# One-core latent attention and mixture-of-experts block: pair 0's weights first in the opening on two load queues, and the attention run-out interleaved with the first feed-forward batch

## The chip, the cores and the metric

One core of a Trainium2 chip runs the whole program. The metric is the device time of one execution in microseconds (us). Five engines work side by side, each with its own in-order list of instructions: TensorE (PE in the profile, its weight loads PEld), VectorE (DVE), ScalarE (ACT), GpSimd (POOL) and SyncE (SP), which here only issues transfers. They wait for one another by semaphores.

## What is computed

A layer over x of 8 batches x 512 rows x 256 columns: x = layernorm(x + attention(x)), then x = layernorm(x + feed_forward(x)).

```
q  = (x @ wq_a + b) @ wq_b + b          # rank 64, 16 heads of 128 + 64 (rotated)
kv = (x @ wkv_a + b)[:, :64] @ wkv_b + b   # rank 64, 16 heads of 128 (key) + 128 (value)
scores = (q_nope . k_nope + rope(q_pe) . rope(k_pe)) / sqrt(128)
out = softmax(scores) @ v @ wo + b
...
gate = x @ Wg + bg                       # 8 columns, the best 6 kept
w = softmax(gate over the kept)[:, :6]
h = silu(x @ Wgate_n + bgate_n) * (x @ Wup_n + bup_n)      # 6 routed experts of 128
y = sum_n w_n * (h_n @ Wdown_n + bdown_n) + silu(x @ Ws_up + b) @ Ws_down + b   # 2 shared units
```

## The kernel before

The key weights are absorbed: for each head the product of its no-position query weights and its key weights (wqn, wkn; 64 x 64) goes into the query weights wq_split, so that scores come straight from the 64-wide latents. Most operands are split in a high and a low half (fp32r), and a product is three matmuls: high x high, high x low, low x high. ACT makes the high halves by a cast, DVE or POOL the low halves by a subtraction.

**Attention** runs over 64 items (8 batches x 8 pairs of heads). The function `walk` runs `step` once per item on each engine, as a pipeline: in the step of item S its scores, row maxima and exponentials are made in four blocks (k = 0 to 3), the query of the next item Q is projected, and older items are carried on: R (its inverse sums), T (`values_of`), U (scaling, high and low half), O (`project`, into z_bank) and N. The probabilities are turned in 32 x 32 blocks by DVE (`turn_block`) and regrouped by 16 transfers per item on SP's queue (`regroup`), which also spreads the inverse sums (inv_dram, inv_b). When the last item's scores are done, items 4 to 7 of the last batch are still in the pipeline; what carries them to the end is the run-out.

**The opening**: SP issues all loads, beginning with the absorbed weights of all heads (wqn, wkn, b_qn), wq_raw, b_q, then w_a, x_t, rope and the rest. TensorE makes the absorbed products of all 16 heads (L416) and their bias (L422), the two projections of batch 0 (`latent`, L430), then the three query products of item 0 (`query`, L448). ACT copies the absorbed products into wq_raw (L719, L720) and casts all of it (L723); DVE subtracts all of it (L896), then takes the latents, the keys (`key_low`, L919) and v_next (L925), and then step 0's first row maximum (L994).

**The run-out and the feed-forward**: after the walk SP waits for item 6's regrouped transfers, loads the shared and routed weights into the arena (L378, L379), regroups item 7, and loads w_out and sel (L382, L384). TensorE turns batch 0's rows (`turn`), projects items 4 and 5, routes batch 0 (`route`, L595), does items 6 and 7, and then waits for z_set, that is, for DVE's `residual`, before `ff_batch(0)` begins. A `ff_batch` has 8 units: two shared (one product each, into banks 0 and 1), six routed (two products each, the second into banks 2 and 3, L617 to L619). ACT makes the bias and the tanh of each unit (L849, L852), DVE the gating, ACT the high half of the hidden rows (L839), POOL the low half (L1254), and `down_unit` accumulates into z_bank, two or three units later. Between units 1 and 2 the rows of the next batch are turned (L587) and routed; its transfer (L394, L403) comes from x1_scratch, into which the attention's result has been stored. POOL's `normalise_rows` (L1196 to L1199) ends each batch.

## Time and profile before

| | |
|---|---|
| median of 3 runs (lowest, highest) | 1271.43 us (1269.91, 1273.34) |
| profiled execution, its span | 1272.29 us, 1270.5 us |
| PE busy | 1173.9 us, 92% of the span |
| DVE, ACT, POOL busy | 80%, 55%, 54% |
| mean granted TensorE clock | 0.975 of 2.4 GHz |
| opening, up to item 0's first row maximum | 37.97 us |
| last scores of the attention to unit 2 of the first feed-forward batch | 910.20 to 972.08 us |
| one feed-forward batch in the loop | 36.66 us |

Shares of busy time are means over stages with different limits, and a busy PE isn't PE at its peak, since matmuls are pipelined. A granted clock of 1.00 is 2.4 GHz, of 0.50 it is 1.2 GHz. Times in a trace are counted from the first instruction; what the execution takes beyond the span (1.79 us) lies around it.

### The profile page before, as it was taken

How to read it: one execution, taken by the hardware profiler on the slowest of the kernel's cores; microseconds unless marked ns; L12 is line 12 of the kernel's file. 1: busy time of each engine (PE TensorE's matmuls, PEld its weight loads, DVE VectorE, ACT ScalarE, POOL GpSimd, SP SyncE). 2: the span in 40 equal slices, each digit the busy share in tenths (PEclk: the TensorE clock that was granted, in tenths of full speed). 3: DMA queues.
4: the chain of work that ended last, by engine and by line, in shares of the span. 5: the costliest groups of instructions: out<-in, count | busy, mean ns of one | idle time of the engine just before them, and what ended most of it. 6: DMA issues, size and time to landing. Idle time of an engine off the chain costs nothing.

```text
span 1270.5 us, 18841 instructions
## 1 busy us (share of the span) xinstructions
PE 1173.9 (92%) x5680; PEld 799.8 (63%) x5680; DVE 1020.7 (80%) x1382; ACT 696.1 (55%) x1582; POOL 692.0 (54%) x510
## 2 busy tenths in 40 slices
PE   6889999999999999999999999999767999999995
PEld 4655565556556556556655655656436888888885
DVE  2689999899899989989998998999634666766664
ACT  2466565565656566566666666665433545445552
POOL 1355566665756666575666557657414344444354
PEclk8899999999999999999999999999977999999998
DMA  6178687778868777787887788688861011111010
GB/s 261 28 189 188 147 200 184 191 183 199 197 164 203 188 183 182 193 200 170 200 191 181 175 199 201 166 191 190 201 179 67 17 47 36 50 50 35 31 34 34
DMA packets 107406, 188.16 MB, mean 148 GB/s; under 512 B 29800, under 2 KB 67056, under 8 KB 106736
## 3 DMA queue, kind: packets, MB, share of 16 engines
q1 hardware_dynamic: 107376, 187.80, 60.2%
q8 instruction: 14, 0.23, 0.1%
q14 instruction: 16, 0.13, 0.0%
HBM read 44.06 MB, written 9.44 MB: 42 GB/s over the span
## 4 chain that ended last, share of the span: by engine, by line
PE 43%; DVE 15%; SPq 11%; issue 11%; POOL 11%; ACT 4%; DMA 3%; POOLq 0%; DVEq 0%; ACTq 0%
SPq L328 10%; PE u_bank L478 7%; DVE arena L946 4%; PE s_bank L617 4%; PE s_bank L619 4%; PE s_bank L618 4%; PE q_bank L448 3%; PE s_bank L514 3%; PE s_bank L516 3%; PE s_bank L515 3%; DVE neg_max L994 3%; POOL q_lo L1215 2%; PE q_bank L430 2%; POOL roped L1220 2%; DVE rot L931 2%
## 5 line engine op out<-in xcount | busy, mean ns | idle before, releaser
L776 ACT ACTIVATE arena<-s_bank,neg_max 128x512 f32<-128x512 f32 x512 | 347.1, 684 | 237.4 <-DVE neg_max L994 234.5
L994 DVE TENSOR_REDUCE neg_max<-s_bank 128x2 f32<-128x1024 f32 x256 | 307.0, 1199 | 37.8 <-PE s_bank L516 37.1
L946 DVE STREAM_TRANSPOSE arena<-arena 128x1024 f32<-128x1024 f32 x256 | 315.3, 1232 | 12.7 <-ACT arena L776 9.8
L478 PE MATMUL u_bank<-arena,v_lat 128*64 128x512 f32 x1024 | 250.4, 611 | 11.6 <-DMA arena<-arena 11.5
L1215 POOL TENSOR_TENSOR q_lo<-roped,q_hi 128x512 fp32r<-128x512 f32 x128 | 167.1, 1305 | 170.1 <-ACT q_hi L739 170.1
L514 PE MATMUL s_bank<-k_hi,q_hi 128*128 128x512 f32 x512 | 214.2, 418 | 12.0 <-ACT arena L776 8.9
L516 PE MATMUL s_bank<-k_hi,q_lo 128*128 128x512 f32 x512 | 202.1, 395 | 0.0
L515 PE MATMUL s_bank<-k_lo,q_hi 128*128 128x512 f32 x512 | 202.0, 394 | 0.0
L1254 POOL TENSOR_TENSOR u_lo<-arena,u_hi 128x512 fp32r<-128x512 f32 x64 | 89.2, 1394 | 167.7 <-ACT u_hi L839 166.9
L448 PE MATMUL q_bank<-cq,wq_split 128*128 128x512 f32 x384 | 132.0, 425 | 28.2 <-DVE rot L931 11.1
L478 PEld LDWEIGHTS u_bank<-arena,v_lat 128*64 128x64 f32 x1024 | 62.9, 137 | 134.2 <-issue 116.2
L514 PEld LDWEIGHTS s_bank<-k_hi,q_hi 128*128 128x128 f32 x512 | 96.5, 188 | 77.8 <-POOL q_lo L1215 43.3
L1220 POOL TENSOR_TENSOR roped<-roped,rot 64x512 f32<-64x512 f32 x64 | 81.6, 1275 | 113.5 <-DVE roped L937 113.5
L1210 POOL TENSOR_TENSOR u_lo<-u_raw,u_hi 128x512 fp32r<-128x512 f32 x64 | 82.7, 1292 | 95.7 <-ACT u_hi L757 95.7
L448 PEld LDWEIGHTS q_bank<-cq,wq_split 128*128 128x128 f32 x384 | 62.1, 191 | 92.9 <-DVE roped L937 29.1
L1152 DVE SCALAR_TENSOR_TENSOR arena<-arena 128x512 f32<-128x512 f32 x64 | 54.6, 854 | 70.9 <-ACT arena L852 59.8
L516 PEld LDWEIGHTS s_bank<-k_hi,q_lo 128*128 128x128 f32 x512 | 96.7, 189 | 22.2
L515 PEld LDWEIGHTS s_bank<-k_lo,q_hi 128*128 128x128 f32 x512 | 96.6, 189 | 22.1 <-issue 3.3
L739 ACT CAST q_hi<-roped 128x512 fp32r<-128x512 f32 x128 | 78.8, 615 | 55.3 <-POOL roped L1226 45.2
L776 ACT ACTIVATION_READ_ACCUMULATOR arena<-s_bank,neg_max 128x1 f32 x512 | 100.9, 197 | 0.0
L849 ACT ACTIVATE arena<-s_bank,b_pre 128x512 f32<-128x512 f32 x64 | 44.1, 689 | 95.9 <-PE s_bank L619 95.6
L1224 POOL TENSOR_TENSOR roped<-roped,rope 64x512 f32<-64x512 f32 x64 | 84.2, 1315 | 9.2
(147 smaller groups left out, 2152.6 us busy)
## 6 DMA issues: line engine op xcount, KB each, us to landing
arena<-arena SPq DMA_DIRECT2D x1024, 128.0 KB, 2.4
inv_b<-inv_scratch SPq DMA_DIRECT2D x128, 128.0 KB, 3.4
x_t<-in_xT SPq DMA_DIRECT2D x8, 512.0 KB, 5.6
x_b<-in_x SPq DMA_DIRECT2D x8, 512.0 KB, 6.0
x_scratch<-z SPq DMA_DIRECT2D x8, 512.0 KB, 3.9
x_t<-x_scratch SPq DMA_DIRECT2D x8, 512.0 KB, 4.0
x_b<-x_scratch SPq DMA_DIRECT2D x8, 512.0 KB, 3.2
out<-z SPq DMA_DIRECT2D x8, 512.0 KB, 3.2
```

The lines of the kernel that those rows point to most:

```text
L328: sp.dma_start(probs_t[32 * g:32 * g + 32, S.buf, pi * 1024:(pi + 1) * 1024], turn_b[32 * pi:32 * pi + 32, S.buf, g * 1024:(g + 1) * 1024])\
L448: mm = pe.matmul(q_bank[:], wq_split[:, Q.pair, s, c * P:(c + 1) * P], cq[:], start=(s == 0), stop=(s == 1))
L478: mm = pe.matmul(u_bank[64 * h:64 * h + 64, :], v_lat[:, kt], rhs, start=(kt == 0), stop=(kt == TT - 1))
L514: pe.matmul(dst, q_hi[:, S.buf, h, cols], k_hi[:, h], start=True, stop=False)
L515: pe.matmul(dst, q_hi[:, S.buf, h, cols], k_lo[:, h], start=False, stop=False)
L516: mm = pe.matmul(dst, q_lo[:, S.buf, h, cols], k_hi[:, h], start=False, stop=True)
L776: e = act.activation(probs[:, k % 2, m * SEQ:(m + 1) * SEQ], s_bank[k % 2][:, m], ACT.Exp, bias=neg_max[:, S.buf, j:j + 1], accum_out=sums ...
L946: dve.transpose(rows[:, k // 2, 8 * (k % 2):8 * (k % 2) + 8], probs[:, k % 2].rearrange("p (a g c) -> p a g c", a=8, g=4)).then_inc(turned ...
L994: dve.tensor_reduce(neg_max[:, S.buf, 2 * k:2 * k + 2], s_bank[k % 2][:], AX.X, ALU.max, negate=True).then_inc(rowmax[k], 1)
L1215: pool.tensor_tensor(q_lo[:, Q.buf, h], roped[:, h], q_hi[:, Q.buf, h].bitcast(F32), ALU.subtract)\
L1220: pool.tensor_tensor(roped[0:ROPE, 0], roped[0:ROPE, 0], rot[0:ROPE], ALU.add).then_inc(q_added[0], 1)
L1254: pool.tensor_tensor(h_lo[:, SLOT[u]], hidden[:, u % 2], h_hi[:, SLOT[u]].bitcast(F32), ALU.subtract)\
```

## The change

**Opening.** ACT issues seven loads on its own queue: the absorbed weights of pair 0's two heads, b_qn, wq_raw of pair 0 and b_q, then the other heads' absorbed weights. SP begins with w_a and x_t, and ends with the routed weights raw_in, which get a place of their own. TensorE makes pair 0's absorbed product, the projections, and the query products of item 0 with the other heads' absorbed products between them (into z_bank). The query weights are split in three pieces: pair 0, pairs 1 to 3 in the opening, pairs 4 to 7 inside step 0, with a wait on wq_lo_set before items 1 and 4 use theirs, and before SP's first regroup.

**Last step.** In the step without a next query, ACT casts raw_in in four pieces and POOL subtracts them.

**Run-out.** The small shared weights are loaded into rot before item 6 is regrouped; sel and the rows of batch 1 before item 7 is; w_out after it. TensorE projects item 4 ahead of turning batch 0's rows (into banks 0 and 1), does item 6, the router, item 5, and begins the feed-forward batch 0 without waiting for z_set. Item 7's values and project(6) come inside unit 2, project(7) and the router of batch 1 inside unit 3, whose first `down_unit` waits for z_set. ACT waits for both late loads (sel, w_out) before the batch; w_out is cast inside unit 3 in two pieces, and its low half made by POOL in four. Normalising the last attention batch moves behind POOL's low half of unit 5. SLOT, the buffers' order, and the arena's layout change with it.

```diff
-SLOT = [0, 1, 2, 0, 1, 2, 0, 1]
+SLOT = [2, 0, 1, 2, 0, 1, 2, 0]
...
-        raw_in = view(2048, DC * 2 * ROUTED * HID)
-        raw_sh = view(5120, DC * SHARED * HID)
+        raw_in = sb("raw_in", [P, DC * 2 * ROUTED * HID])
+        raw_sh = rot
...
@@ block.sync
-            for dst, src, loaded in ((wqn, t["wqn"], m_loaded), (wkn, t["wkn"], m_loaded), (b_qn[:], t["b_qn"], m_loaded),
-                          (wq_raw, t["wq_raw"], q_loaded), (b_q[:], t["b_q"], q_loaded),
-                          (w_a[:], t["w_a"], k_loaded), (x_t[:], t["xT"][:, :, 0:SEQ], xt_loaded),
+            for dst, src, loaded in ((w_a[:], t["w_a"], wa_loaded), (x_t[:], t["xT"][:, :, 0:SEQ], xt_loaded),
...
+                                     (wq_raw[:, 1:], t["wq_raw"][:, 1:], q_loaded),
...
+            sp.dma_start(raw_in[:], t["w_in"]).then_inc(fw_in_loaded, 16)
...
+            sp.wait_ge(wq_lo_set, 3)
             regroup(Item(sp, 0, 0))
...
             sp.dma_start(y_tok.rearrange("p t d -> p (t d)"), x1_dram[0]).then_inc(y_loaded, 16)
+
+            sp.wait_ge(q_added[1], BATCH * PAIRS + 1)
+            sp.dma_start(raw_sh[:], t["w_sh"]).then_inc(fw_loaded, 16)
             regroup(Item(sp, last, PAIRS - 2))
             sp.wait_ge(pt_set[0], 1024 * BATCH)
-            sp.dma_start(raw_sh, t["w_sh"]).then_inc(fw_loaded, 16)
-            sp.dma_start(raw_in, t["w_in"]).then_inc(fw_loaded, 16)
+            sp.dma_start(sel_raw, t["sel"]).then_inc(fw_late_loaded, 16)
+            sp.wait_ge(y_turned, 1)
+            sp.dma_start(y_tok.rearrange("p t d -> p (t d)"), x1_dram[1]).then_inc(y_loaded, 16)
             regroup(Item(sp, last, PAIRS - 1))
             sp.dma_start(raw_out, t["w_out"]).then_inc(fw_late_loaded, 16)
-            sp.wait_ge(pt_set[1], 1024 * BATCH)
-            sp.dma_start(sel_raw, t["sel"]).then_inc(fw_late_loaded, 16)
             sp.wait_ge(z_set, BATCH + 1)
...
@@ block.tensor
+            pe.wait_ge(first_m_loaded, 16 * 3)
+            absorbed(range(2), in_first)
+            absorbed_bias(range(2))
+            pe.wait_ge(wa_loaded, 16)
             latent(0, q_bank, first)
             latent(1, bank[3], first)
             pe.wait_ge(wq_lo_set, 1)
             pe.wait_ge(cq_set, 1)
             pe.wait_ge(k_read, 1)
-            for c in (2, 0, 1):
-                query(first, c)
+            query(first, 2)
+            pe.wait_ge(m_loaded, 16 * 2)
+            absorbed(range(2, 6), in_rest)
+            query(first, 0)
+            absorbed(range(6, 10), in_rest)
+            query(first, 1)
+            absorbed(range(10, HEADS), in_rest)
+            absorbed_bias(range(2, HEADS))
...
             items = walk(pe, step)
+            project(items[4])
             pe.wait_ge(exp_done[2], BATCH * PAIRS + 1)
-            pe.wait_ge(exp_done[3], BATCH * PAIRS + 1)
-            turn(0)
-            project(items[4])
+            turn(0, 0)
             for kt in range(TT):
                 values_of(items[6], kt)
+            pe.wait_ge(small_loaded, 16 * 6)
+            route(0, bank[4])
             project(items[5])
-            pe.wait_ge(small_loaded, 16 * 6)
-            route(0, bank[2])
-            for kt in range(TT):
-                values_of(items[7], kt)
-            project(items[6])
-            project(items[7])
...
+                    if first and u == SHARED:
+                        pe.wait_ge(in_lo_set, BLOCKS)
...
+                            else:
+                                pe.wait_ge(exp_done[3], BATCH * PAIRS + 1)
                             turn(pe.snap(b + 1))
+                            if first:
+                                weights_turned()
...
+                    if first and u == 2:
+                        for kt in range(TT):
+                            values_of(items[7], kt)
+                        project(items[6])
+                    if first and u == 3:
+                        project(items[7])
+                        route(pe.snap(b + 1), bank[5])
...
+                    if first and u == 3:
+                        pe.wait_ge(fw_hi_set, 4)
+                        pe.wait_ge(fw_lo_set, 2)
+                        pe.wait_ge(z_set, BATCH + 1)
...
-            pe.wait_ge(fw_hi_set, 2)
-            pe.wait_ge(fw_lo_set, 2)
-            pe.wait_ge(z_set, BATCH + 1)
+            pe.wait_ge(fw_hi_set, 1)
+            pe.wait_ge(fw_lo_set, 1)
             ff_batch(0, True, True)
...
@@ block.scalar
+            def inner_high(k):
+                if k == 0:
+                    act.wait_ge(fw_in_loaded, 16)
+                    act.wait_ge(qproj[1], BATCH * PAIRS)
+                cols = slice(768 * k, 768 * k + 768)
+                act.copy(wq_split[:].rearrange(flat)[:, cols], raw_in[:, cols]).then_inc(in_hi_set, 1)
...
+                    if Q is None:
+                        inner_high(k)
+                    if k == 1 and O is None and S.pair == 0:
+                        weights_high(4, PAIRS)
...
+            weights_high(1, 4)
+            key_high(first, 1)
             query_high(first, 1)
+            act.wait_ge(b_q_set, 2)
             items = walk(act, step)
...
+                    if first and u == 2:
+                        u_high(items[7])
+                        act.wait_ge(o_done, BATCH * PAIRS + 1)
+                    if first and u == 3:
+                        act.wait_ge(o_done, BATCH * PAIRS + 2)
+                        for k in range(2):
+                            act.copy(w_out_hi[:, 4 * k:4 * k + 4], raw_out[:, 4 * k:4 * k + 4]).then_inc(out_hi_set, 1)
...
-            act.wait_ge(fw_late_loaded, 16 * 2)
-            act.copy(sel, sel_raw).then_inc(fw_hi_set, 1)
...
+            act.wait_ge(fw_late_loaded, 16)
+            act.copy(sel, sel_raw).then_inc(fw_hi_set, 1)
+            act.wait_ge(fw_late_loaded, 16 * 2)
             ff_batch(0, True, True)
...
@@ block.vector
+                        if O is None and S.pair == 0:
+                            weights_low(3, 4, PAIRS)
...
+                    if first and u == 2:
+                        scaled(items[7])
+                    if first and u == 3:
+                        residual(items[7])
+                        route(dve.snap(b + 1), bank[5])
...
@@ block.gpsimd
+                    for k in range(BLOCKS):
+                        pool.wait_ge(in_hi_set, k + 1)
...
+                    if u == 5 and first:
+                        normalise_rows(BATCH - 1)
```

## Rows read from the trace of the kernel before

**Rows 1.** Busy time by stretch: engine's us and instructions, granted clock, DMA share, GB/s.
```profile
core 0: us, PE busy (x) PEld busy (x) DVE busy (x) ACT busy (x) POOL busy (x), PEclk, DMA share, GB/s
22.50:42.00 19.50, 10.87 (x26) 6.66 (x26) 9.05 (x13) 5.04 (x10) 6.61 (x5) 0.65 0.05 14
910.20:972.08 61.88, 34.69 (x145) 24.40 (x145) 20.71 (x37) 16.98 (x26) 15.32 (x9) 0.68 0.60 164
1000.17:1036.83 36.66, 36.34 (x221) 31.74 (x219) 24.72 (x50) 18.06 (x30) 16.40 (x11) 1.00 0.14 44
```
**Rows 2.** Time line of SP's queue, attention loop, one issue per item: start, us, instruction.
```profile
343.12 0.33 SPq L322 DMA_DIRECT2D inv_scratch<-inv_t  x1
...
360.63 0.32 SPq L322 DMA_DIRECT2D inv_scratch<-inv_t  x1
...
470.44 0.32 SPq L322 DMA_DIRECT2D inv_scratch<-inv_t  x1
```
**Rows 3.** Time line of the opening, ACT and DVE.
```profile
15.48 2.75 ACT L723 CAST wq_split<-arena 128x3072 fp32r<-128x3072 f32 x1
...
35.48 0.63 ACT L747 ACTIVATE k_hi<-k_rope 64x512 fp32r<-64x512 f32 x1
...
37.97 1.22 DVE L994 TENSOR_REDUCE neg_max<-s_bank 128x2 f32<-128x1024 f32 x1
...
53.25 1.18 DVE L967 TENSOR_TENSOR g_lo<-z_bank,g_hi 128x1024 fp32r<-128x1024 f32 x1
```
**Rows 4.** Time line of the opening, PE (in brackets the idle time before, and its releaser).
```profile
7.12 7.09 PE L416 MATMUL s_bank<-arena 128*128 128x64 f32 x32 [7.12 <-DMA b_qn<-in_b_qn]
...
15.95 3.78 PE L430 MATMUL q_bank<-x_t,w_a 128*128 128x512 f32 x4
...
19.52 2.95 PE L430 MATMUL s_bank<-x_t,w_a 128*128 128x512 f32 x4
...
23.11 0.71 PE L448 MATMUL q_bank<-cq,wq_split 128*128 128x512 f32 x2 [0.64 <-DVE cq L905]
```
**Rows 5.** Transfers issued in the opening: count, KB each, median us from issue to landing.
```profile
arena<-in_wqn SPq DMA_DIRECT2D x1, 1024.0 KB, 4.9
...
arena<-in_wkn SPq DMA_DIRECT2D x1, 512.0 KB, 5.6
```
**Rows 6.** Time line, end of the run-out and first batches, POOL and PE.
```profile
954.71 1.02 POOL L1196 TENSOR_TENSOR rstd<-var_e,minus_half 128x4 f32<-128x4 f32 x1 [6.48 <-DVE var_e L987]
...
965.51 1.97 PE L587 MATMUL s_bank<-ident,x_t 128*128 128x128 f32 x8 [7.42 <-DMA x_t<-x_scratch]
...
994.80 1.29 POOL L1254 TENSOR_TENSOR u_lo<-arena,u_hi 128x512 fp32r<-128x512 f32 x1 [3.14 <-ACT u_hi L839]
...
1005.21 1.03 PE L587 MATMUL s_bank<-ident,x_t 128*128 128x128 f32 x8
...
1007.78 2.05 PE L595 MATMUL u_bank<-w_g,roped 128*128 128x128 f32 x16
```
**Rows 7.** Time line of SP's queue in the run-out.
```profile
934.98 0.60 SPq L382 DMA_DIRECT2D arena<-in_w_out  x1
```
**Rows 8.** Transfers issued from 894 to 975: count, KB each, median us to landing.
```profile
x_t<-x_scratch SPq DMA_DIRECT2D x3, 512.0 KB, 3.2
...
arena<-in_w_out SPq DMA_DIRECT2D x1, 1024.0 KB, 7.4
```
**Rows 9.** Time line of ACT in the second feed-forward batch, first and last of six instructions.
```profile
1004.00 0.69 ACT L849 ACTIVATE arena<-s_bank,b_pre 128x512 f32<-128x512 f32 x1
...
1007.13 0.59 ACT L819 COPY roped<-s_bank 128x512 f32<-128x512 f32 x1
```
**Rows 10.** Time line of PE, run-out and first feed-forward batch.
```profile
938.94 4.09 PE L478 MATMUL u_bank<-arena,v_lat 128*64 128x512 f32 x16 [0.47 <-DMA arena<-arena]
...
944.36 0.28 PE L493 MATMUL z_bank<-g_hi,u_lo 128*128 128x256 f32 x1
...
974.43 0.39 PE L617 MATMUL s_bank<-k_hi,wq_split 128*128 128x512 f32 x1
...
980.97 0.40 PE L617 MATMUL s_bank<-k_hi,wq_split 128*128 128x512 f32 x1
```

More of the change, by code:

```diff
@@ L412, in _, with absorbed, absorbed_bias, in_first @@
         def _(pe):
-            pe.wait_ge(m_loaded, 16 * 3)
-            for h in range(HEADS):
-                mm = pe.matmul(bank[h // 8][:, (h % 8) * 64:(h % 8) * 64 + 64], wqn[:, h], wkn[:, h],
-                               start=True, stop=True)
-            mm.then_inc(m_made, 1)
-            for h in range(HEADS):
-                r = 64 if h % 2 == 0 else 0
-                mm = pe.matmul(bank[2][r:r + 64, h:h + 1], wkn[:, h], b_qn[:, h:h + 1], start=True, stop=True)
-            mm.then_inc(m_made, 1)
+            def absorbed(heads, place):
+                for h in heads:
+                    pe.matmul(place(h), wqn[:, h], wkn[:, h], start=True, stop=True)
+            def absorbed_bias(heads):
+                for h in heads:
+                    r = 64 if h % 2 == 0 else 0
+                    mm = pe.matmul(bank[2][r:r + 64, h:h + 1], wkn[:, h], b_qn[:, h:h + 1], start=True, stop=True)
+                mm.then_inc(m_made, 1)
+            def in_first(h):
+                return bank[0][:, h * 64:h * 64 + 64]
+            def in_rest(h):
+                at = (h - 2) * 64
+                return z_bank[:, at // SEQ, at % SEQ:at % SEQ + 64]
             def latent(c, dst, L):
@@ L527, in step @@
                                 pe.wait_ge(v_next_set, Q.b1)
+                            if O is None and Q.pair in (1, 4):
+                                pe.wait_ge(wq_lo_set, 2 if Q.pair == 1 else 3)
                             query(Q, 2)
@@ L781, in step @@
                             u_high(U)
+                    if Q is None:
+                        inner_high(k)
+                    if k == 1 and O is None and S.pair == 0:
+                        weights_high(4, PAIRS)
                     if k == 1 and values is not None:
@@ L1037, in _ @@
             key_low(first, 0)
+            dve.wait_ge(m_made, 2)
+            query_bias(1, PAIRS)
+            weights_low(2, 1, 4)
             key_low(first, 1)
@@ L1158, in ff_batch @@
                                 down_rows(dve.snap(b - 1))
-                            if more:
+                            if first:
+                                weights_in()
+                            elif more:
                                 route(dve.snap(b + 1), bank[5])
@@ L1171, in ff_batch @@
                        .then_inc(h_set[u % 2], 1)
-            dve.wait_ge(fw_hi_set, 5)
+                    if first and u == 5:
+                        all_stats(items[7])
+                        dve.wait_ge(stats_set, TT * BATCH)
+                        all_means(items[7])
+            dve.wait_ge(fw_hi_set, 2)
             dve.tensor_tensor(b_rows[64:64 + EXPERTS], b_down[:], b_rows[0:EXPERTS].bitcast(F32), ALU.subtract)\
@@ L1252, in ff_batch @@
                 for u in range(UNITS):
+                    if first and u == 1:
+                        u_low(items[7])
+                    if first and u == 2:
+                        out_low(0)
+                        out_low(1)
+                    if first and u == 3:
+                        out_low(2)
+                        out_low(3)
                     pool.wait_ge(h_hi_set[u % 2], at[u // 2 + 1])
```

202 lines of the change are left out of this document (113 added, 89 removed).

## The prediction

> **What bounds the kernel now.** I read four views in this order: the stretches by engine, the chain of waits, the time lines of the opening and of the run-out, and the transfers. The kernel has three stages with different limits. In the feed-forward batches TensorE is busy for 36.34 of 36.66 us at the upper clock level [rows 1]: only less matmul work would help there, and the change takes none away. The attention loop repeats with 109.81 us for eight pairs (360.63 to 470.44), the same pair of every batch starting at the same distance [rows 2]; its body isn't edited, so I let it move as a block. What is left are two seams. Up to the first row maximum of pair 0 at 37.97 the engines work one after another, and from 22.5 to 42 TensorE is busy for 10.87 of 19.50 us at a granted clock of 0.65 [rows 1, 3]. Between the attention loop and the second unit of the first feed-forward batch (910.20 to 972.08) it is busy for 34.69 of 61.88 us at 0.68 [rows 1], a good part of that at the lower level of 1.2 GHz. So the time is to be looked for in some 38 and some 62 us.
>
> **The opening, step by step.** Before, all 16 heads' absorbed weights come first on TensorE (7.12 to 15.95, 8.83 us with their bias products), then the projections (15.95 to 22.47, 6.52 us), then three query products of 0.71 us [rows 4]; ACT casts all 3072 columns in 2.75 us, and DVE subtracts them ahead of everything it has to do for pair 0 [rows 3]. After, only pair 0's weights are ahead. The first thing that TensorE truly waits for is x_t (512 KB, second on SP's queue behind w_a's 256 KB), with ACT's loads running beside it. Before, 1 MB had landed 4.9 us after its issue at the start, and the next 0.5 MB 5.6 us after an issue half a us later [rows 5]. If SP's loads had the engines to themselves, x_t's 0.75 MB would land at about 5.0; if both queues share evenly, it is 1.5 MB and some 6.8. I take 6.0, since ACT's first loads are small. The Trainium skill says in "DMA: Bandwidth & Descriptors", section "Issuing engines are not separate DMA queues", that loads started by several engines run on the same 16 DMA engines and only save issue time; by it the landing is 6.8, and the forecast below becomes 0.8 us longer. No run here shows two queues yet.
>
> From 6.0 TensorE is fed without a stop: projections 6.52, three query products 2.13, and the other 14 heads between them, 14/16 of 8.83 = 7.73 [rows 4]. That is 22.4. Then ACT: copies of the rest (1.27 for all, from 14.21, the end of the absorbed products, to 15.48, the cast's start [rows 3, 4]), the cast of pairs 1 to 3, 3/8 of 2.75 = 1.03, and two casts of 0.63 for the second key tile [rows 3]: 25.95. From the end of these casts to the first row maximum DVE needs what it needed before, 37.97 - 36.11 = 1.86 [rows 3]: 27.8, so **-10.2 us**. The wait of the second query product for item 1's low weights lies before that point, and so costs nothing.
>
> Given back: pairs 4 to 7 are split inside step 0. ACT's cast (half of 2.75, 1.4 us) falls where it waits for row maxima; uncovered it would cost these 1.4. DVE's subtraction of 1536 columns, by the one of 1024 (g_lo, 1.18 us [rows 3]) 1.77 us, stands right behind that g_lo, where DVE runs without a pause: **+1.8** (bounds 0, if TensorE is late anyway, and 1.8). The clock: TensorE was at the lower level when step 0 began; now it enters from a filled stretch but still pauses for 3 us or so before step 0. Six score products and two query products of 512 columns at 1.2 instead of 2.4 GHz are 0.2 us each, some 1.6 in all; I take half, **-0.8** (0 to -1.6). Net **-9.2**, with the landing, the clock and about 1 us of hand-overs -6 to -12. SP's new wait for wq_lo_set stands in front of pair 0's 16 regroup transfers, but these need the inverse of step 1 anyway, a full step later. The 1.5 MB of the routed weights now go out last in the opening, where nothing is waiting behind them. In the last attention step ACT casts them in four pieces of 0.7 us (quarter of 2.75), and POOL subtracts 768 columns four times, about 1.9 us each by its 1.29 for 512 [rows 3, 6]; POOL has no query work in that step, and the result is due some 25 us later. Cost nil; without that cover 8 us.
>
> **The run-out, step by step.** SP's queue is the pacemaker here: regroup of pair 6, a wait for its landing, regroup of pair 7, then w_out, issued at 934.98 [rows 7]. After, SP issues one load more in this stretch (small weights, sel, and the rows of batch 1, in place of two): +0.6, the length of an issue [rows 7], so 935.6. TensorE meanwhile does pair 6, the router and both shared units, and then stops: unit 2 needs ACT to have emptied bank 0, and **ACT stands at a wait for w_out's landing before it begins the batch**. This is the new wait; queued behind it are all of ACT's work of the batch, and behind that TensorE from unit 2 on, with pair 7's values too. w_out took 7.4 us to land, behind 1.5 MB of w_in that are gone now; 512 KB alone take 3.2 [rows 8]. I take 5.0 for its 1 MB, nearer to the free case: 940.6.
>
> Then: ACT's two bias and tanh pairs and two row copies, 1004.00 to 1007.72 = 3.72 [rows 9], which free banks 0, 2 and 3: 944.3. From unit 2's second product to unit 4's first TensorE took 980.97 - 974.43 = 6.54 [rows 10]. Put in between now: pair 7's values and project(6), 944.64 - 938.94 = 5.70; project(7), 5.70 - 4.09 = 1.61 [rows 10]; the router of batch 1, 2.05 [rows 6]; and a stop for DVE's residual, about 1.2 by g_lo's 1.18 of the same 1024 columns [rows 3]. The sum is 944.3 + 6.54 + 10.56 = 961.4 against 980.97: **-19.6**. From there TensorE is the bound again. What is moved with it and hidden: POOL's normalising of batch 7 and its store now come after unit 5's low half, and SP loads batch 2's rows only after that store. From the start of normalising to the turned rows it took 965.51 - 954.71 = 10.8; it now starts when that low half ends, 996.09 - 19.6 = 976.5, so 987.3, while TensorE wants the rows at 1005.21 - 19.6 = 985.6 [rows 6]: **+1.7**. Net **-17.9**. Bounds: w_out's landing 3.2 to 7.4 (-1.8, +2.4), the lower clock level after the stop (up to 3.5 on pair 7's products), normalising 0 to 4: -12 to -21.
>
> **The sum.** The profiled execution took 1272.29 us, 0.86 above the median of 1271.43. 1272.3 - 9.2 - 17.9 = 1245.2; from the median 1244.3. I say 1244.
>
> **The rivals.**
> 1. *The two queues get in each other's way*, and the hand-overs of the opening cost more: x_t at 6.8 or later, the rest of the absorbed weights late. The opening gives 5 instead of 9.2: 1248. For it: all loads together are limited by transfer, not by issue. Against: TensorE has 7 us of projections to cover the second lot.
> 2. *ACT's wait for w_out costs all of 7.4, and TensorE stays at the lower level through pair 7.* Run-out 12 instead of 17.9: 1250. For it: the mean granted clock of this whole stretch was 0.68 before [rows 1], with stops of this kind (7.42 us ahead of the turning at 965.51 [rows 6]).
> 3. *Better*: w_out lands in 3.5, the clock stays up in step 0 and the rows of batch 2 arrive in time: 1239.
> 4. *The interleaving doesn't come about*: TensorE is in order, and a wait inside the batch (for pair 7's transfers, or for the lower halves from POOL) holds it all; then the run-out gives only the turned rows and router, some 3 us: 1259.
> 5. *Slower*: the attention loop falls into another rhythm. One pair of each batch takes 17.5 us (343.12 to 360.63) against a mean of 13.7 [rows 2]. Should the shifted opening make it two such pairs, that is 3.8 in each of 8 batches, 30 us: 1274; it decides from about 3.4 us per batch. Against it: the place of the long pair is renewed at every batch border, whatever the phase of the start.
>
> **How the numbers follow.** My sum (1240 to 1248) 0.60; rival 1 0.12; rival 2 0.13; rival 3 0.09; rival 4 0.03; rival 5 0.03. The range 1238 to 1253 takes in the first four. What a measurement of this kernel can tell from no change is about 0.3%, 3.8 us. Faster by more 0.95, within it 0.02 (half of rival 5 and a little of rival 4), slower 0.03.
>
> **What would show it.** First row maximum at 27 to 29 with TensorE fed from about 6; DVE's subtraction of 1536 columns in step 0 without a pause around it; the loop's 109.8 us per batch unchanged; ACT idle up to about 931 on the new axis, released by w_out's transfer, and TensorE idle for about 5 us before it; unit 4's first product at about 952; a short wait for x_t's rows in batch 1; batches of 36.7 us. Wrong it would be if TensorE doesn't stop before unit 2, if the loop's period changed, or if pair 7's low half, rather than w_out, released the batch.

## The result, and the profile after

The changed kernel takes 1252.74 us (median; 1250.48 to 1257.96) against 1270.89 for the kernel before in the same comparison: the ratio is 0.986, with a 95% interval from 0.9826 to 0.9894. The change saves 18 us where 27 were forecast. The time lies 8.7 us above the 1244 on record; set by the ratio against the 1271.43 the forecast started from, it is 1253.6, just outside the range of 1238 to 1253.

The first profile has a span of 1256.1 us. The stretches by engine, of the kernel after, answer to [rows 1]:

```profile
core 0: us, PE busy (x) PEld busy (x) DVE busy (x) ACT busy (x) POOL busy (x), PEclk, DMA share, GB/s
22.50:42.00 19.50, 16.58 (x86) 12.53 (x86) 10.44 (x13) 9.54 (x18) 6.33 (x5) 0.61 0.26 100
910.20:964.64 54.44, 36.88 (x191) 24.70 (x188) 20.16 (x38) 19.36 (x34) 15.73 (x13) 0.81 0.53 138
993.68:1030.33 36.65, 36.35 (x221) 31.72 (x220) 25.41 (x51) 18.18 (x31) 15.82 (x11) 1.00 0.13 44
```

The batches of the feed-forward are what they were (36.65 us). The second stretch ends at the first product of unit 4, which before began at 980.97 [rows 10]: it took 70.8 us and takes 54.4, with TensorE busy for 36.88 of them. The opening has more of TensorE's work in it, but the granted clock there is no higher (0.61 against 0.65). Its time line, PE and then DVE, answers to [rows 3, 4]:

```profile
6.07 1.11 PE L419 MATMUL s_bank<-arena 128*128 128x64 f32 x4 [6.07 <-DMA b_qn<-in_b_qn]
...
13.84 0.71 PE L457 MATMUL q_bank<-cq,wq_split 128*128 128x512 f32 x2 [1.20 <-DVE cq L985]
...
16.92 1.62 PE L419 MATMUL z_bank<-arena 128*128 128x64 f32 x8 [2.37 <-DMA arena<-in_wkn]
...
32.63 1.22 PE L457 MATMUL q_bank<-cq,wq_split 128*128 128x512 f32 x2 [2.92 <-DVE v_next L1005]
...
54.39 0.83 PE L457 MATMUL q_bank<-cq,wq_split 128*128 128x512 f32 x2 [3.63 <-DVE rot L1011]
```
```profile
32.56 1.22 DVE L1074 TENSOR_REDUCE neg_max<-s_bank 128x2 f32<-128x1024 f32 x1
...
48.65 1.18 DVE L1047 TENSOR_TENSOR g_lo<-z_bank,g_hi 128x1024 fp32r<-128x1024 f32 x1
49.76 2.79 DVE L971 TENSOR_TENSOR wq_split<-arena,wq_split 128x1536 fp32r<-128x1536 f32 x1
52.47 1.21 DVE L1074 TENSOR_REDUCE neg_max<-s_bank 128x2 f32<-128x1024 f32 x1
```

TensorE begins at 6.07, the forecast place, but not on x_t: it waited for b_qn, on ScalarE's queue, and first makes pair 0's absorbed products. Then it stops four times: 1.20 us for the latents cq, 2.37 for the rest of wkn, 2.92 for v_next, and in step 1 3.63 behind VectorE's subtraction of pairs 4 to 7. The first row maximum is 5.4 us earlier (32.56 against 37.97 [rows 3]; 10.2 were forecast). In this execution all of it is lost again within the first steps: DVE's sum of a batch with x_b (`residual`), for batches 0 and 6, stands at the same place in the kernel before and in this profile of the kernel after:

```profile
196.16 1.19 DVE L974 TENSOR_TENSOR z<-z_bank,x_b 128x1024 f32<-128x1024 f32 x1
...
853.81 1.19 DVE L974 TENSOR_TENSOR z<-z_bank,x_b 128x1024 f32<-128x1024 f32 x1
```
```profile
195.93 1.18 DVE L1054 TENSOR_TENSOR z<-z_bank,x_b 128x1024 f32<-128x1024 f32 x1
...
854.43 1.19 DVE L1054 TENSOR_TENSOR z<-z_bank,x_b 128x1024 f32<-128x1024 f32 x1
```

From the second mark to the end of the span it is 416.7 before and 401.7 after. The two marks split every run below into opening, loop and the rest. The run-out itself, in the time lines of SP, ACT, PE and POOL of the kernel after, answers to [rows 6, 7, 9, 10]:

```profile
936.51 0.60 SPq L389 DMA_DIRECT2D arena<-in_w_out  x1
```
```profile
943.49 0.69 ACT L916 ACTIVATE arena<-s_bank,b_pre 128x512 f32<-128x512 f32 x1 [9.51 <-DMA arena<-in_w_out]
```
```profile
944.23 0.79 PE L636 MATMUL s_bank<-k_hi,wq_split 128*128 128x512 f32 x1 [7.43 <-ACT arena L916]
...
949.63 3.65 PE L487 MATMUL u_bank<-arena,v_lat 128*64 128x512 f32 x16
...
962.12 0.50 PE L727 MATMUL u_bank<-q_lo,q_hi 128*128 128x512 f32 x1 [0.99 <-DVE gate L1144]
...
964.64 0.40 PE L636 MATMUL s_bank<-k_hi,wq_split 128*128 128x512 f32 x1
```
```profile
979.73 1.01 POOL L1288 TENSOR_TENSOR rstd<-var_e,minus_half 128x4 f32<-128x4 f32 x1
```

ScalarE stands at the wait for w_out as forecast, with TensorE behind it, for 7.43 us where about 5 were forecast. w_out takes 7.0 us from issue to landing (5.0 were taken).

### The profile page after: what moved, and what is told of

It is laid out like the page before. It is cut to its first block, busy times and chain, and to the rows that moved or that the text cites. A ratio compares the mean times of both kernels' runs of the same rounds, so it can differ in the third digit from the quotient of the medians.

```text
span 1256.1 us, 18857 instructions
## 1 busy us (share of the span) xinstructions
PE 1167.9 (93%) x5680; PEld 793.6 (63%) x5680; DVE 1025.1 (82%) x1385; ACT 697.0 (55%) x1588; POOL 699.5 (56%) x517
## 4 chain that ended last, share of the span: by engine, by line
PE 46%; DVE 15%; issue 11%; POOL 11%; SPq 9%; ACT 4%; DMA 3%; ACTq 0%; POOLq 0%; DVEq 0%
PE u_bank L487 8%; SPq L331 8%; DVE arena L1026 4%; PE s_bank L636 4%; PE q_bank L457 4%; PE s_bank L525 4%; PE s_bank L638 4%; PE s_bank L637 4%; PE s_bank L527 3%; PE s_bank L526 3%; DVE neg_max L1074 3%; POOL q_lo L1307 2%; PE q_bank L439 2%; POOL roped L1312 2%; DVE rot L1011 2%
## 5 line engine op out<-in xcount | busy, mean ns | idle before, releaser
L525 PE MATMUL s_bank<-k_hi,q_hi 128*128 128x512 f32 x512 | 214.3, 419 | 10.3 <-ACT arena L828 10.0
```

Of the source, the lines that this page charges most:

```text
L525: pe.matmul(dst, q_hi[:, S.buf, h, cols], k_hi[:, h], start=True, stop=False)
```

## Experiments

My theory at this point: the run-out gives some 15 us; the opening's gain is eaten by TensorE's stop for the rest of the absorbed weights, by the subtraction in step 0, and by the clock, which falls behind such stops. The rival: the loop's rhythm takes up whatever the opening gains. All runs together, with times in us; "mark 0" and "mark 6" are the sums of batches 0 and 6 in the profiled execution, "rest" is from mark 6 to the end of its span, "low" is the time from 14 to 60 at the lower clock level, by windows of 2 us. In each of the comparisons the kernel before has a median of 1270.3 to 1270.9, so that medians of different rows can be set side by side:

| kernel | median (lowest, highest) | first row max. | low | mark 0 | mark 6 | rest |
|---|---|---|---|---|---|---|
| before, first profile | 1271.43 (1269.91, 1273.34) | 37.97 | 13.6 | 196.16 | 853.81 | 416.7 |
| before, again (e6) | 1271.22 (1268.34, 1273.43) | 37.95 | 17.1 | 197.63 | 856.20 | 413.8 |
| after, first profile | 1252.74 (1250.48, 1257.96) | 32.56 | 23.9 | 195.93 | 854.43 | 401.7 |
| after, again (e5) | 1253.85 (1250.08, 1255.64) | 28.95 | 6.8 | 190.08 | 846.93 | 401.4 |
| e1 run-out only | 1258.35 (1257.44, 1259.70) | 36.96 | 10.2 | 195.68 | 854.08 | 401.8 |
| e9 opening only | 1268.14 (1264.37, 1271.97) | 28.50 | 10.2 | 191.89 | 849.69 | 413.1 |
| e2 subtraction moved | 1252.26 (1250.85, 1252.63) | 31.33 | 17.1 | 190.96 | 848.87 | 401.8 |
| e10 the same again | 1252.69 (1248.15, 1253.24) | 30.68 | 17.1 | 190.96 | 848.17 | 403.0 |
| e3 rest of weights alone | 1253.43 (1251.85, 1256.08) | 29.07 | 10.3 | 191.27 | 849.70 | 402.0 |
| e4 e2 and e3 | 1248.45 (1246.85, 1253.21) | 29.24 | 10.2 | 186.21 | 844.43 | 403.1 |
| e7 e4, small loads first | 1247.73 (1244.61, 1250.77) | 27.20 | 6.8 | 186.05 | 844.20 | 400.7 |
| e8 e7, w_out early | 1237.73 (1236.47, 1240.41) | 27.67 | 3.4 | 184.53 | 842.08 | 393.8 |
| e11 w_out early alone | 1247.14 (1245.13, 1250.12) | 31.29 | 20.5 | 195.24 | 853.03 | 390.3 |
| e12 e8, one stop filled | 1235.63 (1234.47, 1238.45) | 27.19 | 0 | 183.41 | 840.64 | 392.1 |
| e13 after, stops filled | 1250.40 (1249.05, 1251.44) | 29.76 | 3.4 | 189.99 | 847.24 | 401.4 |
| e14 e13 and e2 | 1246.06 (1244.67, 1246.23) | 29.03 | 0 | 185.14 | 842.80 | 400.1 |

**e1, the run-out alone.** The opening's loads, waits and orders are those of the kernel before; all else is the kernel after.

```diff
+            pe.wait_ge(m_loaded, 16 * 3)
+
+            for h in range(HEADS):
...
-            pe.wait_ge(first_m_loaded, 16 * 3)
-            absorbed(range(2), in_first)
```

> The opening of the kernel before (one list of loads on SP, all absorbed weights ahead of the first query product, one subtraction of the whole low part) under the run-out of the changed kernel. By the theory (the run-out carried the gain, some 15 to 16 us; the opening's gain was lost again within the first two steps) this takes 1253 to 1256, the same as the changed kernel within 2 us, and its first reduce comes at about 38 while the fourth reduce of step 1 comes at about 65.8 as in both kernels. By the rival (the opening kept some of its 9 us, and the run-out gave less than the trace suggests) it takes 1258 to 1262.

Ratio 0.9906 (0.9891 to 0.9921): 12.3 us. This is on the rival's side of what was expected: the run-out gives less than the pair of first profiles shows, so by the medians the opening keeps some 5.6 us, and the first profile of the changed kernel, its longest execution, wasn't typical of it.

**e2, e3, e4, the two suspects in the opening.** e2 moves the subtraction from block 3 to block 2 of step 0; e3 has SP hold back the loads that are wanted late; e4 does both.

```diff
                     if k == 2:
+                        if O is None and S.pair == 0:
+                            weights_low(3, 4, PAIRS)
...
                     if k == 3:
...
-                        if O is None and S.pair == 0:
-                            weights_low(3, 4, PAIRS)
```
```diff
-                                     (ident[:], t["ident"], k_loaded),
-                                     (wq_raw[:, 1:], t["wq_raw"][:, 1:], q_loaded),
+                                     (ident[:], t["ident"], k_loaded)):
+                sp.dma_start(dst, src).then_inc(loaded, 16)
+
+            sp.wait_ge(m_loaded, 16 * 2)
+            for dst, src, loaded in ((wq_raw[:, 1:], t["wq_raw"][:, 1:], q_loaded),
```

> The changed kernel with VectorE's subtraction of pairs 4 to 7 (2.79 us) moved from the last block of step 0 to its third block, where VectorE waits 2.92 us for the scores. By the theory it then costs no time on the path: step 1's first reduce comes at about 49.7 instead of 52.5, TensorE's stop of 3.63 us ahead of the query product there is gone, the granted clock is not lowered in 54 to 58, and 3 to 4 us are left at the end of the opening: 1249 by the ratio to the changed kernel. By the rival (the loop's own rhythm takes up whatever the opening gains) the time stays within 1 us of the changed kernel's, with the first reduce of step 1 earlier all the same.

> The changed kernel with SP waiting for the rest of wqn and wkn before it issues the rest of wq_raw, wv, wo and what follows. By the theory (the DMA engines share their time between the two queues, so that the loads that are wanted late delay the ones that are wanted first) wkn's rest lands at about 11 instead of 16.8, TensorE's stop of 2.37 us ahead of the product at 16.92 goes, the granted clock stays up longer and the first reduce comes at 29 to 30 instead of 32.56; as the subtraction in step 0 still stands in the way, 2 to 3 us of it are left: 1250. By the rival (ScalarE's queue has a pace of its own) wkn's rest still takes 13 us, nothing is gained and the loads held back cost up to 4 us.

> The last two edits together. If the stop for the absorbed weights and the subtraction in step 0 are what ate the opening's gain, this gives back 6 to 7 us: 1246, with the first reduce at 29 to 30 and the fourth reduce of step 1 at 59 to 60 instead of 65.6. If the loop's rhythm takes it up, the time stays at 1252 to 1253.

Alone, neither shows in the median (1252.26 and 1253.43), and both expectations missed by 3 us; together they give 4.3 us, 2 less than expected. Yet each moved what it was to move. Transfers of the kernel after, then of e4 (KB, us from issue to landing):

```profile
arena<-in_wqn ACTq DMA_DIRECT2D x1, 896.0 KB, 10.6
...
x_t<-in_xT SPq DMA_DIRECT2D x1, 512.0 KB, 4.7
...
arena<-in_wkn ACTq DMA_DIRECT2D x1, 448.0 KB, 13.2
```
```profile
arena<-in_wkn ACTq DMA_DIRECT2D x1, 448.0 KB, 9.2
```

With SP's late loads held back, wkn lands 4.0 us sooner, and TensorE's stop ahead of the absorbed products is gone in e3 and e4. The Trainium skill, "DMA: Bandwidth & Descriptors", section "Issuing engines are not separate DMA queues", says that loads started by several engines share the same 16 DMA engines; the trace agrees. That rule was weighed for x_t alone, which landed as taken (1.22 + 4.7 = 5.9); the second lot on ScalarE's queue is what it bit.

In e3 the first row maximum comes at 29.07, no earlier than in the changed kernel's second profile (28.95, below): SP's wait also held back the last of the six small loads, and VectorE stood for it.

```profile
28.99 0.17 DVE L1129 TENSOR_SCALAR b_pre<-b_pre 128x8 f32<-128x8 f32 x1 [1.83 <-DMA before<-in_before]
```

The subtraction, too, still stands in front of step 1. With it moved as well, mark 0 comes 5.1 us earlier (186.21 against 191.27). The gain then passes through the loop undiminished: mark 6 comes 5.3 us earlier. That is against the rhythm.

**e5 and e6, both kernels a second time.**

> The changed kernel as it is, for a second profile and more times, since its first profile (span 1256.1) came from the longest of its four executions and the kernel with the subtraction moved was no faster than its median. If the opening differs from one execution to the next (the clock falling at 17 in the first profile), this profile has a span near 1251 and shows the first reduce at 27 to 30, or the fourth reduce of step 1 near 61, with the clock low over a shorter stretch; by the theory without such a difference the fourth reduce of step 1 stands at 65.6 again and the 5 us lie elsewhere.

> The kernel before as it is, for a second profile on the chip of the others. If its opening is steady, the first reduce stands at 38 again, the fourth of step 1 at 65.8, and batch 0's sum with x_b at 196.2 (all within 0.5); if the stretch with the low clock varies here too, the last of these lies at 192 to 196, and the run-out's own worth (from batch 6's sum to the end, 416.7 before and 401.7 to 403.1 after) is then the part that holds for all runs.

The same program has quite another opening: first row maximum at 28.95, mark 0 at 190.08, span 1248.3. What differs is where the clock falls. Windows of PE for the kernel after, first and then second profile (length, busy time and products, granted clock, DMA share, GB/s):

```profile
14.00:20.00 6.00, 3.63 (x16) 0.78 1.04 439
20.00:28.00 8.00, 8.00 (x55) 0.50 0.89 330
28.00:38.00 10.00, 7.08 (x21) 0.51 0.02 8
```
```profile
14.00:20.00 6.00, 4.18 (x27) 1.00 1.05 439
20.00:28.00 8.00, 4.14 (x47) 1.00 0.90 333
28.00:38.00 10.00, 9.62 (x42) 0.83 0.02 5
```

In the first, the clock is at 1.2 GHz from about 17 to 37; in the second only for a few us behind TensorE's stops at 24 and 46. The spread of the changed kernel goes with the clock over the whole execution: of its eight executions the three shortest (1250.08 to 1252.15) have a mean granted clock of 0.986 to 0.988, the three longest (1255.55 to 1257.96) 0.977 to 0.981. The kernel before varies too (e6: mark 0 at 197.63, outside what was expected), but it had a long low stretch in both of its profiles. And its rest was 2.9 us shorter than in the profile on which I had worked: 413.8 against 416.7, with a granted clock of 0.88 instead of 0.80 from 900 to 950.

**e9, the opening alone**, is e1 the other way round: the new opening under the old run-out.

> The changed kernel's opening under the run-out of the kernel before. The changed kernel against the one with the run-out alone gives 5 to 6 us for the opening, the two profiles of the changed kernel at the sum of batch 0 with x_b anything from 0 to 7.5. By the theory (the opening's own chain is some 5 to 9 us shorter to the first reduce, VectorE's subtraction with the stop behind it takes 4.3 back, and the stretch at the lower clock decides the rest from execution to execution) the time is 1264 to 1267, and scatters more than the kernel before. By the rival (opening and run-out help each other, so that each alone is worth less than its difference) it is 1269 or more.

Ratio 0.9985 (0.9969 to 1.0000): 2.2 us, and 7.6 us between its shortest and longest execution. The time lies between the theory's 1264 to 1267 and the rival's 1269 or more. Its profile is of one of its short executions (1264.62). The two halves alone make 14.5, the whole change about 17.6 by these medians; with intervals of 0 to 3.9 and 10.0 to 13.9 that isn't told apart from a plain sum.

**e7 and e8, what stands next.** In e4 VectorE waited for the last of the small loads, right before the first row maximum:

```profile
29.16 0.17 DVE L1129 TENSOR_SCALAR b_pre<-b_pre 128x8 f32<-128x8 f32 x1 [2.21 <-DMA before<-in_before]
```

e7 issues the six small loads ahead of SP's wait. e8 also issues w_out earlier, ahead of the rows of batch 1 and of pair 7's regrouping; since sel and w_out count on one semaphore, ScalarE then waits for both before it copies sel:

```diff
             sp.dma_start(sel_raw, t["sel"]).then_inc(fw_late_loaded, 16)
+            sp.dma_start(raw_out, t["w_out"]).then_inc(fw_late_loaded, 16)
...
             regroup(Item(sp, last, PAIRS - 1))
-            sp.dma_start(raw_out, t["w_out"]).then_inc(fw_late_loaded, 16)
...
-            act.wait_ge(fw_late_loaded, 16)
+            act.wait_ge(fw_late_loaded, 16 * 2)
             act.copy(sel, sel_raw).then_inc(fw_hi_set, 1)
-            act.wait_ge(fw_late_loaded, 16 * 2)
```

> The kernel with both edits (rest of the absorbed weights alone, subtraction in idle time) and the six small loads issued ahead of SP's wait instead of behind the large loads, since there VectorE waited 2.21 us at 29.16 for the last of them before the first reduce. By the theory the first reduce comes at 27.0 (the 27.8 that was forecast for the change) and the time is 1246.3, 2 us under the kernel with both edits; by the rival (the product of pair 0's low half is next, at 25 to 27.5) 1 us or less.

> The kernel of the run with the small loads first, and w_out issued on SP's queue ahead of pair 7's regrouping instead of behind it (its place in SBUF is free once pair 6's blocks have been moved). In the changed kernel ScalarE waits 9.51 us for w_out at 943.49 and TensorE 7.43 us at 944.23 behind it, and the clock falls to the lower level there. By the theory w_out lands near 931, ScalarE goes on at 934.2, the wait that ends last is then pair 7's regrouped block (about 939 to 940 for the product of values), and 6 to 8 us go: 1239. By the rival (w_out's transfer delays pair 7's regrouping by as much as it saves) 2 us or less.

e7 has the row maximum where it was expected (27.20; 27.8 were forecast for the change), but only 0.7 us of it in the median, which can't be told from nothing. e8 takes 10.0 us more, 1237.73; in its profile 6.9 of them lie in the rest.

**e11, w_out early on the changed kernel.**

> The changed kernel with w_out issued ahead of pair 7's regrouping, and nothing else. On top of the better opening the same edit took 10 us. If its worth is in the run-out alone, it takes 9 to 10 us here too: 1243; the sum of batch 7 with x_b then comes 96 to 98 after that of batch 6 (106.3 in the changed kernel, 97.0 in the run with the better opening), and TensorE has no stop of 7.43 us there. By the rival (the clock's phase in the opening shifts the run-out) 5 us or less.

1247.14: 5.6 us, between theory and rival. In its profile the stop of 7.43 us is gone, and the wait that ends last is pair 7's regrouped block:

```profile
918.94 0.43 SPq L386 DMA_DIRECT2D arena<-in_w_out  x1
```
```profile
936.91 3.65 PE L487 MATMUL u_bank<-arena,v_lat 128*64 128x512 f32 x16 [2.64 <-DMA arena<-arena]
```

Its rest (390.3) is 11 us under the changed kernel's, so the mechanism is the same as in e8; why the median shows only half of that stays open. The five executions of e11 all have a mean granted clock of only 0.982 to 0.985, though the low stretch in the run-out is shorter, so the long low stretch of its opening may have been in all of them; only one has a profile.

**e10, e2 again.**

> The changed kernel with the subtraction in VectorE's idle time once more, for a second profile and more times: its steps 0 and 1 were 4.3 us shorter than those of the changed kernel, its median only 0.5 to 1.6. If the place of the lower clock is a matter of the execution, this profile shows it over another stretch than 19.7 to 37.7, and the longest and shortest of all its executions differ by 5 us or more; if the earlier subtraction itself brings the clock down, the fall stands near 20 and the rise near 37 again.

The low stretch lies at 18 to 35 once more, and the times spread over 5.1 us in nine executions of the two runs. The earlier subtraction can't be what brings the clock down there: it runs at 42.09 and 41.34 in the two profiles, long after the fall. Two of e10's executions have a mean granted clock of 0.987 and 0.989 and take 1249.17 and 1248.15; the other three, at 0.980 to 0.982, take 1252.69 to 1253.24. So two causes are mixed in the medians: the clock and the subtraction.

**e12, e13, e14, the clock taken out.** These put products on TensorE whose results nothing reads into its stops: e12 twelve into e8 ahead of the wait for v_next; e13 the same and eight ahead of the wait for wkn into the changed kernel; e14 moves the subtraction as well.

```diff
+                            if O is None and S.pair == 0:
+                                pe.wait_ge(wq_full, 2)
+                                for d in range(12):
+                                    pe.matmul(z_bank[:, d % 2], wq_split[:, 0, 0, 0:P], cq[:], start=True, stop=True)
                             if Q.pair == 1:
                                 pe.wait_ge(v_next_set, Q.b1)
...
             query(first, 2)
+            for d in range(8):
+                pe.matmul(u_bank[:], wq_split[:, 0, 0, 0:P], cq[:], start=True, stop=True)
             pe.wait_ge(m_loaded, 16 * 2)
```

> The kernel with w_out early and all edits of the opening, and twelve more products on TensorE, whose results nothing reads, between the scores of blocks 0 and 1 of step 0 and the wait for v_next, where TensorE stops for 3.99 us and the clock then lies at the lower level from 26 to 29. Twelve of 0.24 us fill 2.9 of it. If it is the stop that brings the clock down, the clock stays up from 14 to 60 and the time is 1 to 2 us shorter: 1236; if the clock falls in that stretch whatever TensorE does, it falls at 22 to 27 again and the time is the same or 1 us longer.

> The changed kernel with products on TensorE whose results nothing reads: eight ahead of its wait for the rest of wqn and wkn, and twelve ahead of its wait for v_next. If the two stops bring the clock down, it stays up from 14 to 50 (it may still fall behind the subtraction, at 50 to 54), the first reduce stands at 28 to 29, the sum of batch 0 with x_b at 188 to 190, the time at 1249 to 1250, and the times scatter less than the 8 us of the changed kernel. If they do not, the fall stands at 17 to 20 again in some executions and the time is 1253 or more.

> The same with VectorE's subtraction of pairs 4 to 7 in the third block of step 0. With the clock out of the way, the subtraction's own worth shows: 4.3 us by the steps (2.7 of VectorE's time and 1.6 of the slower step behind it), so 1245, with the sum of batch 0 at 184 to 185. If the loop takes up part of it, as the medians without the filled stops suggest, it is 1 us: 1248 to 1249.

PE windows of e8, then of e12:

```profile
22.00:26.00 4.00, 1.12 (x5) 1.00 0.84 301
26.00:30.00 4.00, 2.89 (x7) 0.64 1.00 408
```
```profile
22.00:26.00 4.00, 3.42 (x15) 1.00 0.87 293
26.00:30.00 4.00, 2.98 (x12) 1.00 1.02 421
```

With the stop filled the clock stays at 2.4 GHz, and the median is 2.1 us lower with more work in the kernel, though the ranges of five executions each overlap. In e13 the clock stays up from 14 to 50 and falls only behind the subtraction; the median is 2.3 us below that of the changed kernel's eight executions (1252.74 for these too), again with overlapping ranges, and the spread is 2.4 us instead of 7.9. What is shown is the clock; the 2.1 and 2.3 us are uncertain in size. e14 against e13 is then the subtraction's own worth: 1250.40 - 1246.06 = **4.3 us**, with ranges that don't overlap, as expected. DVE's time lines of e13, then e14:

```profile
41.22 1.23 DVE L1080 TENSOR_REDUCE neg_max<-s_bank 128x2 f32<-128x1024 f32 x1 [2.92 <-PE s_bank L527]
...
44.63 2.78 DVE L977 TENSOR_TENSOR wq_split<-arena,wq_split 128x1536 fp32r<-128x1536 f32 x1
47.34 1.21 DVE L1080 TENSOR_REDUCE neg_max<-s_bank 128x2 f32<-128x1024 f32 x1
50.61 1.18 DVE L1080 TENSOR_REDUCE neg_max<-s_bank 128x2 f32<-128x1024 f32 x1
55.13 1.23 DVE L1080 TENSOR_REDUCE neg_max<-s_bank 128x2 f32<-128x1024 f32 x1 [1.52 <-PE s_bank L527]
```
```profile
37.52 2.32 DVE L977 TENSOR_TENSOR wq_split<-arena,wq_split 128x1536 fp32r<-128x1536 f32 x1
40.51 1.23 DVE L1080 TENSOR_REDUCE neg_max<-s_bank 128x2 f32<-128x1024 f32 x1 [0.67 <-PE s_bank L527]
...
43.92 1.21 DVE L1080 TENSOR_REDUCE neg_max<-s_bank 128x2 f32<-128x1024 f32 x1
47.19 1.18 DVE L1080 TENSOR_REDUCE neg_max<-s_bank 128x2 f32<-128x1024 f32 x1
50.10 1.21 DVE L1080 TENSOR_REDUCE neg_max<-s_bank 128x2 f32<-128x1024 f32 x1
```

From one row maximum to the next across the subtraction it is 6.12 us in e13 and 3.41 in e14; from step 1's second row maximum to its third 4.52 against 2.91, at the lower clock behind TensorE's stop. The two make 2.71 + 1.61 = 4.3.

The fastest version is e12: 1235.63 us, ratio 0.9731 (0.9710 to 0.9752) to the kernel before.

## Why the prediction was wrong

**The opening failed: -9.2 forecast, -2.2 measured alone and -5.6 on top of the run-out.** By its own steps:

- *"From 6.0 TensorE is fed without a stop"* was wrong. x_t landed at 5.9, but TensorE waited for b_qn until 6.07, so that the agreement with 6.0 is luck; pair 0's own products, which the sum leaves out, then put the projections at 7.43. Behind them TensorE stopped for cq (1.20 us in the first profile) and for the rest of wkn (2.37). I had reckoned the shared engines for x_t only, and not for the 1.3 MB behind it. That is rival 1, in its second half: "the rest of the absorbed weights late".
- *The clock, -0.8*: I counted what is gained if the clock is up for half of step 0, and not that it may fall sooner than before, in the middle of the absorbed products. What it costs the changed kernel is about 2.3 us, the worth of the two filled stops by the medians (e13).
- *VectorE's subtraction, +1.8, bounds 0 and 1.8*, measured 4.3, beyond both bounds. I scaled it from g_lo, whose first input lies in PSUM; in the opening 1152 columns took 1.36 with none of POOL's instructions beside them, which gives the same 1.8 for 1536. Here the piece took 2.79 us, and a subtraction of POOL's had begun just before it (POOL of the kernel after):

```profile
49.65 1.29 POOL L1307 TENSOR_TENSOR q_lo<-roped,q_hi 128x512 fp32r<-128x512 f32 x1 [2.80 <-ACT q_hi L784]
```

The Trainium skill, "GPSIMD Engine Reference", section "Specifications", says that GpSimd shares its SBUF interface with VectorE and contends with its instructions that have two SBUF inputs; the durations agree. In these traces the instruction that begins second pays: POOL's ends at 50.94, and the piece 1.61 us after that; in e14 POOL's lies at 36.95 to 38.22, and the piece, from 37.52, takes 2.32 and ends 1.62 us after it. Where VectorE begins first it keeps its length: in e13 1152 columns take 1.36 from 24.93, and an instruction of POOL's from 25.01 takes 2.44 instead of 1.29. And I left out what a longer VectorE does to TensorE: a stop of 3.63 us and a slower step behind it, 1.6 us more.

- *"DVE needs what it needed before", 1.86* from ScalarE's casts to the first row maximum, was wrong: 2.96 us in the changed kernel's first profile and 3.54 in its second and in e7. The subtraction of pairs 1 to 3 now ends only when the casts do, and the low half of the keys behind it takes longer, with an instruction of POOL's beside it; first before, then in e7:

```profile
36.15 1.38 DVE L919 SCALAR_TENSOR_TENSOR k_lo<-k_rope,k_hi 64x512 fp32r<-64x512 f32 x2 [4.46 <-ACT k_hi L747]
```
```profile
23.79 2.33 DVE L1002 SCALAR_TENSOR_TENSOR k_lo<-k_rope,k_hi 64x512 fp32r<-64x512 f32 x2
...
27.20 1.21 DVE L1077 TENSOR_REDUCE neg_max<-s_bank 128x2 f32<-128x1024 f32 x1
```

- *The first row maximum at 27.8* was nearly met, at 27.20, in e7, where no load is in the way, but by luck: TensorE ended the absorbed products at 20.2 instead of 22.4, and VectorE took back 1.7 of that. The 7.73 reckoned for the other heads' products is what they take at the lower clock (1.62 + 1.80 + 2.65 + 1.66 in the first profile); at the upper they took 4.43 in e7. With the clock and the subtraction taken out of the changed kernel (e14), mark 0 is 11.0 us earlier than in the first profile of before (12.5 than in the second), and mark 6 too by 11.0 (842.80 against 853.81). That this is the forecast's -10.2 and -0.8 together is luck as well: e14's first row maximum comes at 29.03, 1.2 late, and from there to step 1's first it takes 14.89 us instead of 16.39, with the clock up.

So the opening is -11.0 + 2.3 for the clock + 4.3 for the subtraction = -4.4, between the two that were measured; the first term is of one pair of profiles, the others are differences of medians.

**The run-out held in its mechanism; two sizes were off: -17.9 forecast, -12.3 measured.** SP issued w_out at 936.51 (935.6 forecast); ScalarE and TensorE behind it stood where they were forecast to stand; from w_out's landing to unit 4 it was 943.49 to 964.64 = 21.2 us (20.8 forecast), with 0.99 for the residual (1.2); from unit 4 to the end the kernel lost 291.46 - 289.53 = 1.9 (1.7 forecast; normalising begins at 979.73). One mis-sized term is w_out's landing, 7.0 us instead of 5.0: with the 1.5 MB of w_in gone from ahead of it, it is hardly quicker than before (7.4 [rows 8]). So rival 2 was right on this point, and the lower clock it named is there too: unit 2's products at 944 take 0.63 us each, against 0.39 for a product at 974 in [rows 10]. Against the first profile of before the rest falls by 15.0 us; the median's 12.3 is 2.7 less, about what the run-out of that profile was longer than the next one's of the same kernel (2.9); e9, with the old run-out, has 413.1 as well. So the other mis-sized term is the run-out before, from which the forecast subtracts. I took a single execution of a stretch at 0.68 of the clock for the rule.

The misses add up: 2.3 (clock), 2.5 (subtraction) and 2.9 to 5.6 (run-out) are 7.7 to 10.4, against 8.4 between the 1244.3 of the sum and 1252.74. The prediction set rivals 1 and 2 side by side, each with the rest of the sum intact; both came about in part, and their 5 and 12 us together would have given 1254.4.

**The other rivals.** The loop's rhythm (rival 5) fell: the sums of batches move through the loop with the opening's gain, and the same pair of two neighbouring batches is 109.59 us apart in the changed kernel (109.81 before [rows 2]).

```profile
361.32 0.32 SPq L325 DMA_DIRECT2D inv_scratch<-inv_t  x1
...
470.91 0.32 SPq L325 DMA_DIRECT2D inv_scratch<-inv_t  x1
```

Rival 4 fell with e1. What stays open is why the clock fell at 17 to 20 in four of the six profiles in which TensorE had stopped for wkn (first profile, e2, e10, e11), and at 27 to 30 in the other two (e5, e9). The four had stopped longest between the projections and the product that waits for wkn: 3.57, 2.47, 1.96 and 2.65 us, against 1.94 and 1.04. But 1.96 and 1.94 lie too close for the length alone to decide.

## What to carry to other kernels

A stop of TensorE costs more than its length when the clock falls behind it: look at the granted clock behind each stop. Where a stop of a few us can't be removed, products that nothing reads can hold the clock up; here the medians fell by 2.1 and 2.3 us, within overlapping ranges, and the changed kernel's times scattered over 2.4 us instead of 7.9. Of loads that are split over two queues, hold back those that are wanted late, by a wait, since they slow the ones that are wanted first, but look at what else stands behind that wait: alone it gained nothing here, as a small load that was wanted early was held back with the rest. A step whose forecast depends on the clock needs more than one profile of before: between two profiles of the same program the end of the opening (mark 0) differed by 5.9 us and the run-out by 2.9.

## What was not expected of the hardware

Up to the moved subtraction at 41 us, e10 and the changed kernel are the same program. In e10 the clock fell at 18 to 20 and TensorE had the lower clock for 17.1 us of the opening; in the changed kernel's second profile it stayed up until 29, and the lower clock lasted 6.8 us in all. Between the projections and the product that waits for wkn TensorE had stopped for nearly the same time in both, 1.96 and 1.94 us. And twenty more products on TensorE made the changed kernel steadier, and by the median faster: 1249.05 to 1251.44 in five executions instead of 1250.08 to 1257.96 in eight.
